# Layer 1 of a two-layer kernel: routing further ahead, the experts' results summed earlier and moved over another queue, the second attention pass later in the order

### What does this kernel compute?

```python
xn = layernorm(x)
# attention: q, k, v from latents, half of each head rotated
scores = jnp.where(causal, einsum('bhqd,bhkd->bhqk', q, k) * scale, -inf)
att = softmax(scores); y_attn = (einsum('bhqk,bhkd->bhqd', att, v)) @ Wc
# experts, with a capacity of 32 tokens each, places given in token order over ALL tokens
logits = xt @ wg; e1, e2 = the two best; g1, g2 = their gates / (g1 + g2)
loc1 = cumsum(mask1)[e1] - 1; loc2 = cumsum(mask2)[e2] + counts1[e2] - 1
buf[e * 32 + loc] += xt            # dropped where loc >= 32
yb = einsum('ecd,edf->ecf', buf, we)
y = g1 * v1 * yb[idx1] + g2 * v2 * yb[idx2]
out = x + y_attn + y
```

### What was edited?

AHEAD goes from 7 to 13, which moves MAPPED from half slot 288 to 216; the gathers start 12 instead of 8 half slots behind it. The second pass and all behind it in a sequence come two half slots later. FINAL goes from 376 ... 398 to 318, 326, ... 374, and the sum stands 8 half slots behind each. The loads of YC and seven stores go from SyncE's queue to ScalarE's, each store at least 4 half slots behind its sum and behind its last attention update. Sums and updates of X may now come in either order. Each of the last four sequences has a store of its own, on SyncE. YC takes the memory of the experts' weights, which makes room for the longer ring of transposed inputs (RING = AHEAD + 5).

```diff
--- before.py
+++ after.py
@@ -1026,7 +1026,7 @@
 LEAD = 4
 UNITS = 6
 HS1 = 2 * UNITS
-AHEAD = 7
+AHEAD = 13
 RING = AHEAD + BUF + 1
 NG, NV, BATCHES = E1 * CAP // P, 2, 8
 YBUF, WBUF = 4, 3
@@ -1125,7 +1125,8 @@
     dec = sb("dec_1", [P, 3, CAP]); empty = sb("empty_1", [P, CAP]); second = sb("second_1", [P, CAP])
     idx = sb("idx_1", [P, 2, NG], U32); sgn = sb("sgn_1", [P, NG]); wsl = sb("wsl", [P, 2, 4])
     XG = sb("XG", [P, 2, 4, D + 1]); XGT = sb("XGT", [P, 4, P]); YB = sb("YB", [P, YBUF, 4, D])
-    WE = sb("WE", [P, WBUF, 16, D]); YC = sb("YC", [P, 2, 2, 8, D])
+    WE = sb("WE", [P, WBUF, 16, D])
+    YC = WE[:].rearrange("p b e d -> p (b e d)")[:, 0:2 * 2 * 8 * D].rearrange("p (g c i d) -> p g c i d", g=2, c=2, i=8)
     zeros = sb("zeros", [P, 2 * NTOK * D // (P * NSEQ)])
     S1 = ctx.enter_context(nc.psum_tensor("S1", [P, 2, 512], F32))
     S2 = ctx.enter_context(nc.psum_tensor("S2", [P, 2, 512], F32))
@@ -1175,15 +1176,16 @@
     parts_d, nm_d, xn_d, y_d = scratch["parts"], scratch["nm"], scratch["xn"], scratch["y"]
     FEW = 4 * J1
 
-    PE_AT = dict(xnt=-21, g=-17, count=(-13, -10), map=-3, qk=-20, rot=-18, v=-3, p1=0, nmt=12, p2=17, pv=(21, 24, 26, 30), ot=(32, 35), yt=36, wc=40)
-    ACT_AT = dict(xT=-20, cs=(-12, -9), v=-1, spl=(-15, -12), nm=13, exp=18, osb=(26, 32), yT=39)
-    DVE_AT = dict(top=-15, mk=-13, loc=(-11, -8), oh=-8, add=-2, t1=-18, t2=-15, mx=1, nms=12, epi=(35, 36), x=43)
+    PE_AT = dict(xnt=-21, g=-17, count=(-13, -10), map=-3, qk=-20, rot=-18, v=-3, p1=0, nmt=12, p2=19, pv=(23, 26, 28, 32), ot=(34, 37), yt=38, wc=42)
+    ACT_AT = dict(xT=-20, cs=(-12, -9), v=-1, spl=(-15, -12), nm=13, exp=20, osb=(28, 34), yT=41)
+    DVE_AT = dict(top=-15, mk=-13, loc=(-11, -8), oh=-8, add=-2, t1=-18, t2=-15, mx=1, nms=12, epi=(37, 38), x=45)
     POOL_AT = dict(norm=-23, keep=-13, val=-5, qk=-14, r1=-14, spl=-10)
     SP_AT = dict(xn=-14, parts=(-13, -9, -8), load=-5, nm=12, nm_in=14, we=-16)
     MAPPED = HS1 * (NSEQ - 1 - AHEAD)
-    GATHER = MAPPED + 8
+    GATHER = MAPPED + 12
     EVERY = 10
-    FINAL = (376, 378, 381, 384, 389, 392, 395, 398)
+    FINAL = tuple(GATHER + EVERY * (BATCHES - 1) + 20 + 8 * g for g in range(8))
+    SUMMED = 8
 
     def schedule(eng, half):
 
@@ -1201,6 +1203,13 @@
                         yield n, n % BUF
 
             half(due, ahead, now)
+
+    def updated(n):
+        return HS1 * n + DVE_AT["x"]
+
+    def told_out(g):
+
+        return max(FINAL[g] + SUMMED, updated(4 * g + 3)) + 4
 
     def routing(n):
 
@@ -1242,7 +1251,7 @@
         for s in (parts_out, parts_in, nm_out, nm_in):
             sp.sem_inc(s.sem, LEAD * s.per)
 
-        yv, ov = y_d.rearrange("(c i p) d -> p c i d", c=2, p=P), out.rearrange("(i p) d -> p i d", p=P)
+        ov = out.rearrange("(i p) d -> p i d", p=P)
 
         def weights(b):
             if b >= WBUF:
@@ -1294,26 +1303,12 @@
                     sp.dma_start(QS[64 * r + KQ + 2:64 * r + KQ + 5, m].rearrange("p i t -> p (i t)"),
                                  nm_d[m].rearrange("(x r i) t -> r x (i t)", x=3, r=2)[r]).then_inc(nm_in.sem, 16)
 
-            for g in range(8):
-                if now == FINAL[g]:
-                    if g == 0:
-                        for i in range(YBUF):
-                            sp.wait_ge(scattered[i], 16 * NG // YBUF)
-                    if g >= 2:
-                        sp.wait_ge(added, g - 1)
-                    for c in range(2):
-                        sp.dma_start(YC[:, g % 2, c, :, :], yv[:, c, 8 * g:8 * g + 8, :]).then_inc(y_loaded[g % 2], 16)
-                if g < 7 and now == FINAL[g] + 11:
-                    sp.wait_ge(added, g + 1)
-                    sp.dma_start(ov[:, 8 * g:8 * g + 8, :], X[:, 8 * g:8 * g + 8, :]).then_inc(stored, 16)
-
         schedule(sp, half)
         sp.wait_ge(added, 8)
-        sp.wait_ge(x_upd.sem, x_upd.at(NSEQ - 2, 1))
-        sp.dma_start(ov[:, 56:62, :], X[:, 56:62, :]).then_inc(stored, 16)
-        sp.wait_ge(x_upd.sem, x_upd.at(NSEQ - 1, 1))
-        sp.dma_start(ov[:, 62:64, :], X[:, 62:64, :]).then_inc(stored, 16)
-        sp.wait_ge(stored, 16 * 9)
+        for n in range(NSEQ - 4, NSEQ):
+            sp.wait_ge(x_upd.sem, x_upd.at(n, 1))
+            sp.dma_start(ov[:, n * J1:n * J1 + J1, :], X[:, n * J1:n * J1 + J1, :]).then_inc(stored, 16)
+        sp.wait_ge(stored, 16 * 11)
 
     @block.tensor
     def _(pe):
@@ -1531,6 +1526,7 @@
         nc.scalar.activation(wsl[:, 0, 0:1], ident[:, 0:1], ACT.Sqrt)
         act.wait_ge(stat_step, 7)
         nc.scalar.activation(stats[:, :, 0], q1[:], ACT.Sqrt).then_inc(root_done, 1)
+        yv, ov = y_d.rearrange("(c i p) d -> p c i d", c=2, p=P), out.rearrange("(i p) d -> p i d", p=P)
 
         def half(due, ahead, now):
             for n, m in ahead(ACT_AT["xT"]):
@@ -1572,6 +1568,19 @@
                         act.wait_ge(parts_out.sem, parts_out.at(n - 1, 96))
                     nc.scalar.copy(SPL[:, k], (QK if k == 0 else R1)[:]).then_inc(part_done.sem, 1)
 
+            for g in range(8):
+                if now == FINAL[g]:
+                    if g == 0:
+                        for i in range(YBUF):
+                            act.wait_ge(scattered[i], 16 * NG // YBUF)
+                    if g >= 2:
+                        act.wait_ge(added, g - 1)
+                    for c in range(2):
+                        act.dma_start(YC[:, g % 2, c, :, :], yv[:, c, 8 * g:8 * g + 8, :]).then_inc(y_loaded[g % 2], 16)
+                if g < 7 and now == told_out(g):
+                    act.wait_ge(added, g + 1)
+                    act.wait_ge(x_upd.sem, x_upd.at(4 * g + 3, 1))
+                    act.dma_start(ov[:, 8 * g:8 * g + 8, :], X[:, 8 * g:8 * g + 8, :]).then_inc(stored, 16)
             for b in batch(6, now):
                 act.wait_ge(grouped, b + 1)
                 if b:
@@ -1794,8 +1803,8 @@
                                             ALU.mult).then_inc(epi.sem, 1)
             for n, m in due(DVE_AT["x"]):
                 dve.wait_ge(ep_wc.sem, ep_wc.at(n, 1))
-                if n == NSEQ - 1:
-                    dve.wait_ge(added, 8)
+                if FINAL[n // 4] + SUMMED < now:
+                    dve.wait_ge(added, n // 4 + 1)
                 xs = X[:, n * J1:n * J1 + J1, :]
                 nc.vector.tensor_tensor(xs, EP[:, 0:L].rearrange("p (j d) -> p j d", j=J1), xs, ALU.add).then_inc(x_upd.sem, 1)
             for u in range(UNITS):
@@ -1809,8 +1818,11 @@
                                             S1[:].rearrange("p r (j k) -> p r j k", j=wide_), AX.X, ALU.max, negate=True).then_inc(max_done.sem, 1)
 
             for g in range(8):
-                if now == FINAL[g] + 8:
-                    dve.wait_ge(x_upd.sem, x_upd.at(min(4 * g + 3, NSEQ - 2), 1))
+                if now == FINAL[g] + SUMMED:
+                    for n in range(4 * g + 3, 4 * g - 1, -1):
+                        if updated(n) <= now:
+                            dve.wait_ge(x_upd.sem, x_upd.at(n, 1))
+                            break
                     dve.wait_ge(y_loaded[g % 2], 32 * (g // 2 + 1))
                     x = X[:, 8 * g:8 * g + 8, :]
                     nc.vector.tensor_tensor(x, YC[:, g % 2, 0], x, ALU.add).then_inc(half_added, 1)
```

### What does the profiler show before the change?

The page is one execution under the profiler, slowest core; times in us unless marked ns, Lnnn a source line. Parts: engine busy times, 40 slices in busy tenths (PEclk is TensorE's granted clock), DMA queues, the critical chain, the costliest instruction groups (busy, mean ns, idle before and its releaser), DMA issues. The chain is left out here.

```text
span 2099.2 us, 39052 instructions
## 1 busy us (share of the span) xinstructions
PE 1894.3 (90%) x14321; PEld 1106.2 (53%) x14321; DVE 1675.4 (80%) x2731; ACT 1341.5 (64%) x2423; POOL 1309.0 (62%) x1005
## 2 busy tenths in 40 slices
PE   5789999999999999999999999994799999998985
PEld 3445555555555555555555555552455555554552
DVE  5588888898898987988979888883888888886655
ACT  3577776776777767777677677761355555554652
POOL 2577877868878777787786887863343333333650
PEclk7899999999999999999999999996799999999997
DMA  8633615426245163362451633605444444455558
GB/s 202 155 85 73 141 40 125 101 52 141 75 90 133 30 140 87 67 141 58 106 120 43 136 87 68 141 6 156 123 119 123 117 117 117 117 137 154 163 145 245
DMA packets 211994, 234.86 MB, mean 112 GB/s; under 512 B 31718, under 2 KB 150414, under 8 KB 207694
## 3 DMA queue, kind: packets, MB, share of 16 engines
q1 hardware_dynamic: 207116, 227.95, 43.7%
q0 software_dynamic: 2048, 4.18, 0.7%
q10 hardware_dynamic: 2640, 0.24, 0.1%
HBM read 165.48 MB, written 66.85 MB: 111 GB/s over the span
## 5 line engine op out<-in xcount | busy, mean ns | idle before, releaser
L731 POOL TENSOR_TENSOR dBx<-REP,BC 128x1024 f32<-128x1024 f32 x256 | 603.6, 2360 | 254.7 <-DVE dA L904 224.6
L904 DVE TENSOR_TENSOR_SCAN dA<-dA,dBx 128x512 f32<-128x512 f32 x512 | 626.3, 1223 | 154.4 <-POOL dBx L731 109.9
L403 PE MATMUL UP<-xnT,W 128*128 128x512 f32 x1024 | 517.6, 623 | 49.3 <-ACT hT L605 44.6
L412 PEld LDWEIGHTS DN<-W,hT 128*128 128x128 f32 x4096 | 469.5, 192 | 98.0 <-issue 66.9
L412 PE MATMUL DN<-W,hT 128*128 128x128 f32 x4096 | 495.1, 278 | 0.3 <-ACT GD L612 0.3
L596 ACT ACTIVATE dA<-REP,A 128x512 f32<-128x512 f32 x512 | 354.0, 695 | 86.5 <-DVE PR L913 78.0
L605 ACT ACTIVATE hT<-UP,b 128x512 f32<-128x512 f32 x512 | 355.6, 695 | 66.1 <-PE UP L403 60.6
L913 DVE TENSOR_TENSOR PR<-dA,BC 128x512 f32<-128x512 f32 x512 | 353.6, 691 | 16.0
L403 PEld LDWEIGHTS UP<-xnT,W 128*128 128x128 f32 x1024 | 179.1, 194 | 286.9 <-issue 163.7
L1808 DVE TENSOR_REDUCE NM<-S 128x4 f32<-128x1024 f32 (+1 forms) x192 | 234.1, 1219 | 76.0 <-PE S L1353 75.8
L1567 ACT ACTIVATE PT<-S 128x1024 f32<-128x1024 f32 x192 | 197.1, 1027 | 94.8 <-PE S L1353 94.0
(11 more groups left out here) (251 smaller groups left out, 2618.1 us busy)
## 6 DMA issues: line engine op xcount, KB each, us to landing
BC<-s_b SPq DMA_DIRECT2D x128, 256.0 KB, 5.9
REP<-s_dx SPq DMA_DIRECT2D x124, 256.0 KB, 7.5
REP<-s_delta SPq DMA_DIRECT2D x124, 256.0 KB, 8.9
s_parts<-SPL SPq DMA_DIRECT2D x64, 192.0 KB
KS<-s_parts SPq DMA_DIRECT2D x64, 192.0 KB
QS<-s_parts SPq DMA_DIRECT2D x64, 192.0 KB
s_dx<-tz SPq DMA_DIRECT2D x16, 512.0 KB, 3.1
s_y<-zeros SPq DMA_DIRECT2D x32, 256.0 KB, 2.9
```

What stands on the lines that cost most here:

```text
L403: nc.tensor.matmul(UP[k % 2][:], W1[:, e % E0, f * P:(f + 1) * P], xnT[:, q, :], start=True, stop=True).then_inc(upf.sem, 1)
L412: last = nc.tensor.matmul(DN[:, j * P:(j + 1) * P], hT[:, e % 2, f, j * P:(j + 1) * P], W2[:, e, f, :], start=(f == 0), stop=(f == FB - 1))
L731: nc.gpsimd.tensor_tensor(dBx[:, s % 2], DX[:, h, j:j + 2, :], BC[:, q // 2, q % 2, :].unsqueeze(1).to_broadcast([P, 2, T0]), ALU.mult).th ...
L904: nc.vector.tensor_tensor_scan(h, h, dBx[:, k // 2 % 2, k % 2, :], 0.0, ALU.mult, ALU.add).then_inc(scan_done.sem, 1)
```

### What were the times without the change?

| What | us |
|---|---|
| time, median of three | 2101.07 |
| the profiled execution's own time | 2100.98 |
| its span in the trace | 2099.2 |
| PE busy / DVE busy / ACT busy / POOL busy | 1894.3 / 1675.4 / 1341.5 / 1309.0 |
| updates of X by the attention (L1800), 5th and 6th sequence, start | 1614.82, 1632.18 |
| the same, 21st and 29th sequence, start | 1892.13, 2045.90 |
| 1980 to 2000: PE busy, DVE busy, granted clock | 18.44, 13.09, 1.00 |
| 2060 to 2080: PE busy, DVE busy, granted clock | 11.32, 10.27, 0.66 |
| 2080 to 2100: PE busy, DVE busy, granted clock | 5.82, 9.12, 0.68 |

### What happened to the run time?

Change in run time: +0.64%.

The changed kernel takes 2114.8 us, the median of six runs (2110.58 to 2118.44), against 2100.85 us for the kernel before in the runs beside it (2097.6 to 2107.06, six runs). The ratio is 1.0064, with a 95% interval from 1.0046 to 1.0082: slower by 14 us, or 0.6%, where 7 us less were forecast.

What follows compares the result with a forecast made beforehand. Layer 1 was taken as bound by TensorE in step with VectorE, its end by waits. Doubled routing, placing and experts, attention alone and the last pass gave 2086 us; 6.5 for sums gave about 2092.5 span, 2094 time, range 2083 to 2105.

Steps and rivals of the forecast that it cites:

- Doubled routing: Layer 1, first stretch: six more sequences at a pitch of 19.88 us instead of 17.36 add 15.1 us.
- Placing and experts: Beside placing and experts, eight sequences cost 153.8 us as before, which brings sequence 23 to 1957 us.
- Attention alone: After sequence 23, attention runs alone at 14.5 us a sequence; seven more sequences end at 2059 us.
- The later second pass: In each sequence: the forecast named no cost for the second pass coming two half slots later.
- The old end: Kernel's end: last second pass starts at 2059 us, span ends at 2086, some 13 us less than 2099.2.
- I take 0.8 us lost for each sum: Eight sums between first passes in attention alone: 6.5 us lost in all, ScalarE's issues of loads and stores included.
- The way to the other side: Sums hold up first passes 2.45 us each, issues the exponentials, a gather stalls 5: costs 25 us, ends 2108; slower 0.20.

### Why was the prediction wrong?

The forecast was 2094 us, faster; the kernel took 2114.8 against 2100.85. **The main cause is where the eight sums and their loads now stand.** They were moved from the end of the kernel, where TensorE was busy for 11.3 and 5.8 of 20 us, into a stretch in which TensorE runs attention nearly without a gap, and there they cost 26.2 us: with the loads cut to an eighth and the sums to a few elements, and all else as changed, the kernel took 2088.6 us. Without its allowance for them the forecast comes to 2086 us of span, or about 2088 of time, so that nearly all of the miss lies in that one term.

Step by step:

- **Doubled routing (a sequence routed every 6 half slots instead of every 12) for six more sequences adds 15.1 us: held.** With the second pass in its old place and the routing 13 ahead, the first fifteen updates of X took 262.99 us against 248.14, which is 14.9 more.
- **Placing and experts cost eight sequences as before, 153.8 us: held.** They took 153.9.
- **Attention alone runs at 14.5 us a sequence: right by luck.** It was read off the last full interval before the end, in which TensorE computed q and k for no later sequence. With the order of the kernel before and the routing 13 ahead the pitch is 15.9 us: the six sequences return 10.5 us for the 14.8 that doubled routing took, and routing ahead loses 4.5 us by itself (2105.27 against 2100.75). With the later second pass the stretch does reach 14.5 us, but only with sums and loads cut; in the changed kernel the seven sequences took 127.0 us instead of 101.5.
- **The later second pass (the scores again, then the exponentials) was given no price: missed.** The first update of X comes 4.4 us later, and the pitch grows from 19.87 to 20.17 us beside doubled routing and from 17.36 to 17.64 beside single routing, together 7.5 us up to the fifteenth update. With the second pass put back, the kernel took 2108.78 us, 6.0 less. With sums and loads cut nothing is left of this: 2091.31 us with the second pass put back against 2088.6, with ranges that overlap.
- **The old end goes: held, and was priced too high.** From the update of sequence 29 to the finish it takes 37.0 us, where it took 53.3; the waits of 8.3 us for VectorE and 7.9 us for the negated maxima are gone. From the update of sequence 30 it is 22.0 us, where 27 were forecast. In the trace with both cuts it is 21.4 us, which offsets what the stretches before it took beyond the forecast (5.8 us up to sequence 15, 1.0 in the next eight, 4.8 in the next seven), so that the agreement with 2088 is in part luck.
- **"I take 0.8 us lost for each sum, 6.5 in all, with ScalarE's issues of loads and stores within it": this is the step that failed.** Sums and loads cost 26.2 us, four times that. The forecast had compared VectorE's needs (11 + 3.7 us) with a pitch of 14.5, found them equal, and still booked a small loss; it gave the transfers no price at all. The issues on ScalarE were not to blame for the pitch: with all of them left in and only their size cut, it was 14.5 us.
- **The way to the other side** (each of the eight sums holds up the first pass for its whole 2.45 us, and a gather stalls 5 us more) was near the truth, and was added up too low. 25 us on 2086 of span are 2111, or about 2113 of time, not 2108. The sums alone cost 24.4 us on top of the kernel with both cut, where eight times 2.45 are 19.6; there was no further stall of a gather, since placing and experts took 153.9 us.

How the loss comes about shows in one place of the changed kernel, where one of the eight sums (two halves, X<-WE) stands in front of a maximum (NM<-S) of the first pass, the pass whose scores (S) serve for the row maxima. Its timeline there, start, duration, what, and the idle time before with what ended it:

```profile
2006.46 1.22 DVE L1828 TENSOR_TENSOR X<-WE,X 128x1024 f32<-128x1024 f32 x1
...
2006.65 2.04 POOL L1633 TENSOR_TENSOR t<-t,SPL 128x512 f32<-128x512 f32 x1 [0.73 <-ACT SPL L1569]
2007.13 0.39 PE L1369 MATMUL S<-KS,QS 50*128 50x256 bf16 x4
...
2007.71 2.07 DVE L1830 TENSOR_TENSOR X<-WE,X 128x1024 f32<-128x1024 f32 x1
...
2009.70 1.21 DVE L1817 TENSOR_REDUCE NM<-S 128x4 f32<-128x1024 f32 x1
...
2011.05 0.40 PE L1362 MATMUL S<-KS,QS 50*128 50x128 bf16 x8 [1.47 <-DVE NM L1817]
```

The scores of 2007.13 are finished at 2007.7, but their maximum waits behind both halves of a sum until 2009.70; the next first pass needs the same memory and starts only at 2011.05, and what stands behind it in TensorE's order is late with it. The second half is one of two in eight that took 2.07 us; behind halves of 1.22 and 1.23 us, at 1995.8 and 2032.6, TensorE stood 1.95 and 2.00 us for the maximum. Without the sums a second limit appears: the loads of the experts' results (YC) share the transfers with the attention's own. With the sums cut and the loads whole, TensorE waited 9.0 us for QS, the operand of its scores, in this stretch, and with the loads cut too, 0.2. SyncE, which must see its stores of the operands' parts landed before it loads them, waited 12.6 us for them with the loads whole and 4.9 with the loads cut. So each alone costs most of the full amount (24.4 us for the sums, 16.8 for the loads), and taking away one of them uncovers the other.

The third part is the clock. With the sums cut and the loads whole, the updates of X came after 15.1, 22.7, 13.6 and 22.0 us in turn; those four stretches, with columns as in every such view (length, then busy time of TensorE, weight loads, VectorE, ScalarE, GpSimd, then the granted clock, DMA share, GB/s):

```profile
1998.18:2013.32 15.14, 14.52 (x210) 8.40 (x208) 11.08 (x23) 9.13 (x13) 3.62 (x3) 1.00 0.88 226
2013.32:2036.02 22.70, 18.70 (x210) 9.83 (x208) 10.90 (x21) 9.13 (x13) 3.58 (x3) 0.77 0.76 212
2036.02:2049.66 13.64, 12.88 (x202) 7.13 (x200) 9.82 (x21) 9.13 (x13) 3.62 (x3) 1.00 0.83 230
2049.66:2071.63 21.97, 17.10 (x192) 8.40 (x190) 9.62 (x19) 8.20 (x11) 0.00 (x0) 0.66 0.59 174
```

The second of them holds one wait of 4.0 us for QS; the same 210 matmuls then take 18.7 us instead of 14.5, since the granted clock, 1.00 up to the wait, has a mean of 0.62 in the 13.6 us behind it, between its two levels of 2.4 and 1.2 GHz (1.00 and 0.50), and 0.77 over the whole interval. In the changed kernel it is 0.69 in the 5 us from 1998 on, behind the wait of 1.95 us, with TensorE busy all the time. The page "TensorE: Matmul & The Clock Gate" of the Trainium skill says, in the section "What's actually happening", that the clock follows how busy TensorE has lately been; the trace agrees for the fall, with 0.77 in the interval of the 4.0 us wait and 1.00 in those before and behind it, but in the last interval the clock stayed at 0.50 from 2060 to 2080 us although TensorE was busy for 19.58 us of them.

The three steps from one kernel to the other, by medians: routing ahead +4.5 us (2100.75 to 2105.27), sums, loads and stores moved early and over ScalarE's queue, with the gathers four half slots later and in the old order of the passes, +3.5 (to 2108.78), second pass later +6.0 (to 2114.8). The +3.5 is not clear of the spread of the runs (2102.8 to 2109.21 and 2104.11 to 2115.38). The middle step is a balance: it clears the end, and gives about as much or more back in the middle, where the same work costs 17.5 us (2108.78 against 2091.31) in that order of the passes. Why the later second pass has, with sums and loads cut, the shorter pitch in attention alone and the longer one beside routing was not tried.

### What carries over to other kernels?

Work moved out of an empty end costs what the place that it lands in has no room for. Price it there, by the engine's order and not by its share: two sums of 1.23 us behind one another in front of a maximum on which TensorE's next block depends stop TensorE, though VectorE was busy for only 72% of the changed kernel's stretch of attention alone (80.7 of 111.9 us). When two changes each save little alone, try both together before calling them harmless: here the sums cut saved 9.4 us, the loads cut 1.8, and both 26.2. And take the pitch of a stretch from an interval that holds all the work of that stretch, not from the last one.

### What did the runs show of the hardware?

In the changed kernel with the sums cut and the loads whole, the interval with one wait of 4.0 us on TensorE was 22.7 us long, and the one before it 15.1: 4.2 of the 7.6 us between them were the same matmuls at a lower clock. Over 20 us of the same kernel (2060 to 2080) the granted clock was 0.50 while TensorE was busy for 19.58 us: an engine that looks full can be at half its speed.

In the changed kernel VectorE's second half of a sum took 2.07 us instead of 1.23 at 2007.71, and GpSimd's subtraction beside it 2.04 instead of 1.16. The same came once more, at 2044.66. Both read two operands from SBUF; GpSimd's ended 1.01 us after the first half of the sum did, and VectorE's 1.09 us after GpSimd's. The page "SBUF — State Buffer" of the Trainium skill says, in the section "Who interferes with whom", that a VectorE instruction with two SBUF inputs contends with a GpSimd instruction that reads SBUF, and in the section "SBUF: two separate sides" that one of them holds the ports for its whole length. The trace agrees: each of the two instructions is as long as the rest of the other plus, to within 0.15 us, its own time. With the sums cut to 8 elements a row and the second pass put back, two second halves beside a GpSimd subtraction took 1.02 us instead of 0.17, and one of them, begun at 1997.09, ended at 1998.11, where the subtraction ended at 1998.09.
